# Convolution taps in four loads, leading products first, and a re-ordered queue on every engine of a graph-network kernel

## The chip, the cores and the metric

The kernel runs on all 8 cores of one Trainium2 chip, each with 4 of the 32 graphs and no exchange between cores. The metric is the device time in microseconds of the slowest core. Engines are named as in the profile: PE multiplies matrices, DVE is VectorE, ACT ScalarE, POOL GpSimd, and SP issues transfers.

## What is computed

Two graph layers act on x (32 graphs, 256 nodes, 128 features), each on the rectified layer norm h of its input and added to it. The reference, cut to what matters:

```python
# layer 0, with h in the place of x
xc = transpose(x)
c  = relu(bn(conv1d(xc, conv1_w)))               # width 1
c  = bn(conv1d(c, conv2_w, pad=8))               # 17 taps
x_conv = transpose(relu(c + xc))
s = x @ w_se.T + b_se
A = exp(-dist(s, s)) * mask
x_nmp = A @ relu(x @ w_msg.T + b_msg)
gi, gh = concat(x_conv, x_nmp) @ w_ih.T + b_ih, x @ w_hh.T + b_hh
r, z = sigmoid(gi_r + gh_r), sigmoid(gi_z + gh_z)
out  = (1 - z) * tanh(gi_n + r * gh_n) + z * x
# layer 1
Xp = x @ W_a;  A = Xp @ Xp.T;  A = A / (mag * mag.T)
att = softmax(where(adj > 0, leaky(A), -9e15))
out = elu(att @ x + bias)
```

## The kernel before

The four graphs of a core are b = 0 to 3, in two pairs k = 0 and 1. Every engine has its own queue, written out by hand as a list of calls, and the engines wait for each other by semaphores. An engine takes its calls strictly in the order of that list, so a call that waits holds all that stand behind it.

The second convolution and the gates are done at high precision with operands that are split in two: a value is rounded to fp32r (the high part), and the rest (the low part) is found by a subtraction. A product then takes three matmuls: high weight by high value (L940), high weight by low value (L941), low weight by high value (L942). `product` issues these three in a row:

```python
pe.matmul(out, w_hi, v_hi, start=start, stop=False, skip_group_check=shared)
pe.matmul(out, w_hi, v_lo, start=False, stop=False, skip_group_check=shared)
return pe.matmul(out, w_lo, v_hi, start=False, stop=stop, skip_group_check=shared)
```

The 17 taps are used through even and odd positions: 9 sums of neighbouring taps act on a common input (`c2_sh`, `c2_sl` in weights, slot 0 of `cv_hi`, `cv_lo`), the 8 odd and 9 even taps (`c2_wh`, `c2_wl`) act on differences of neighbours (slots 1 and 2). That is 26 passes of 3 matmuls for each pair. `conv2(k, first, end)` runs passes first to end, so it needs both parts of a weight and of a value before its first matmul. `raw` holds the taps as loaded, `c2_s` the sums. They come in two transfers, taps 0 to 8 (`w_head`) and 9 to 16 (`w_rest`), and all transfers are issued by SP.

The order at the start is: 13 warming matmuls on `ident`; `moments1`, `rstd1_` and `xn1_` (layer norm, DVE, POOL, DVE); `hT_` (two transposes on PE) and `h_cols`; `conv1`, `c1_cols`; `messages` (message and embedding product on PE); `c1_hi`, `c1_lo`, `c1_d`, `d_hi`, `d_lo` (split of the convolution's values); then `conv2(0, 0, 15)`. Graphs 2 and 3 follow with `hT_(2)` and `hT_(3)` in the midst of the convolution of pair 0. `split_bias` on DVE waits for the small transfer of biases, and stands ahead of `xn1_(0)`. The embedding leads to `lrT_`, `dist_operands` and `dist`, its exponential to `edge`, and that to `nmp`. Each graph then has nine gate products (`gate_*`), the state (`gated`, `candidate`, `candidate_tanh`, `keep_`, `new_state`), and `gruT_`. The attention of layer 1 starts with `h2T_`, `h2_cols`, `xp`, `xp_cols`, `scores`, `row_norms`.

Beside its small powers POOL holds subtractions, additions and products of whole tiles, among them `sums_rest`, `d_lo`, `taps_rest(1)`, `gate_rest(1)`, `gate_rest(2)` and `h_rest` of graphs 1 to 3.

Of the kernel before, what the change touches and what calls it, by code (L numbers as in the profile page):

```python
# [7 lines left out]
P = 128  # L8
G = 2
# [9 lines left out]
PASSES = EVEN + ODD + EVEN  # L19
HEAD_TAPS = 9  # L20
HEAD_SUMS = (HEAD_TAPS + 1) // 2
# [18 lines left out]
BANK_HT = (0, 1, 5, 7)  # L40
BANK_CONV1 = (0, 1, 1, 1)
BANK_MSG = (2, 0, 5, 7)
BANK_SIDES = (4, 7)
BANK_DIST = (1, 4, 7, 1)
BANK_NMP = (1, 1, 4, 1)
BANK_COMMON = (1, 2)
BANK_CONV2 = (3, 3)
BANK_HI = (4, 0, 5, 6)
BANK_RZ = (6, 3, 7, 2)
BANK_GRU = (4, 1, 5, 2)  # L50
BANK_H2T = (3, 3, 1, 4)
BANK_XP = (7, 3, 1, 4)
BANK_SCORE = (7, 6, 3, 5, 1, 5, 4, 1)
BANK_IMAG = (4, 6, 5, 3)
BANK_PROB = (3, 6, 7, 5, 1, 7, 4, 6)
BANK_PV = (3, 6, 3, 5, 1, 7, 4, 6)

def build(nc, x, adj, adj_t, small, mid, bias_in, att_in, w_head, w_rest, w_gates, out):
# [6 lines left out]
    with ctx:  # L65
# [25 lines left out]
        g_wh, g_wl = (sb(n, [P, 3, 3 * D], f32r) for n in ("g_wh", "g_wl"))  # L91
        half, eps = sb("half", [P, NT]), sb("eps", [P, NT])
# [24 lines left out]
        dl, dr = two("dl", [P, C], f32r), two("dr", [P, C], f32r)  # L117
# [32 lines left out]
        def ps_rows(n):  # L150
# [4 lines left out]
        small_loaded, mid_loaded, bias_loaded, att_loaded, head_loaded, rest_loaded, gate_loaded = (  # L155
            sem(n) for n in ("small_loaded", "mid_loaded", "bias_loaded", "att_loaded", "head_loaded", "rest_loaded",
                             "gate_loaded"))
        ident_zero, ident_made, eps_made, half_made, pads_made, dist_zero, dist_consts = (
            sem(n) for n in ("ident_zero", "ident_made", "eps_made", "half_made", "pads_made", "dist_zero", "dist_consts"))
        bn_step, gate_step, norms_made, biases_made, bias_split = (  # L160
            sem(n) for n in ("bn_step", "gate_step", "norms_made", "biases_made", "bias_split"))
        sums_split, taps_split, gate_split = sems("sums_split", 2), sems("taps_split", 2), sems("gate_split", 3)
# [6 lines left out]
        conv1_mm, c1_done, c1_hi_done = sem("conv1_mm"), sem("c1_done"), sems("c1_hi_done", B_CORE)  # L169
# [10 lines left out]
        hn_mm, hn_done, rz_mm, in_mm, pos_done = (sem(n) for n in ("hn_mm", "hn_done", "rz_mm", "in_mm", "pos_done"))  # L180
# [1135 lines left out]
```

## Time and profile before

| | |
|---|---|
| time, median of 3 runs | 83.33 us (82.68 to 83.5) |
| the profiled execution | 83.14 us; its slowest core has a span of 81.3 us, the others 79.2 to 80.9 |
| busy share of the span | PE 86%, DVE 79%, ACT 50%, POOL 42% |
| chain that ended last | DVE 32%, PE 32%, ACT 10%, DMA 9% |
| transfers | 5.22 MB, nearly all in the first 20 us |

The span is from a core's first to its last instruction. A busy PE says little here: one fp32r matmul is shown with 0.28 us, while the next starts 0.12 us after it, so it is the starts that are to be read. Each row has its start, then its duration; idle time ahead of it stands in brackets, with what ended it. A weight load is shown apart, as PEld.

### The profile page before, as it was taken

The numbers are of one execution on the slowest core, as the hardware profiler recorded it, in microseconds if no ns is written. First come the engines' busy times: TensorE is split into PE (matmuls) and PEld (weight loads), VectorE is DVE, ScalarE is ACT, GpSimd is POOL, SyncE is SP. The second block draws the span as 40 slices with busy tenths as digits, with TensorE's granted clock in tenths as the row PEclk, the third lists the DMA queues.
The fourth block names the chain that finished last, engine by engine and source line by source line (L and its number), as shares of the span: only waits on it lengthen the run. The fifth ranks groups of instructions, "written<-read, shape, count | busy, mean of one in ns | idle before, by whom it ended". The sixth has DMA issues, their size and how long they took to land.

```text
span 81.3 us, 1554 instructions; the slowest of 8 cores (79.2 to 81.3 us)
## 1 busy us (share of the span) xinstructions
PE 69.8 (86%) x470; PEld 63.2 (78%) x470; DVE 64.1 (79%) x210; ACT 40.4 (50%) x114; POOL 33.9 (42%) x70
## 2 busy tenths in 40 slices
PE   2999895949579999979999899997999988999900
PEld 2999485939459889959999799997997556899700
DVE  5997549999963738597872986699999899999980
ACT  6001617640813175324846215303657989999910
POOL 6038474499990002970230503914003843022660
PEclk9999999999995699999999999999999999999995
DMA  0789999996000000000000000000000000000123
GB/s 13 137 138 257 271 329 260 301 300 257 11 0 0 0 0 0 4 0 0 0 8 0 4 0 0 0 0 0 8 0 0 4 0 0 0 0 0 60 73 133
DMA packets 2604, 5.22 MB, mean 64 GB/s; under 512 B 290, under 2 KB 1700, under 8 KB 2596
## 3 DMA queue, kind: packets, MB, share of 16 engines
q1 hardware_dynamic: 2596, 5.12, 22.4%
q8 instruction: 4, 0.07, 0.3%
q14 instruction: 4, 0.03, 0.1%
HBM read 4.60 MB, written 0.52 MB: 63 GB/s over the span
## 4 chain that ended last, share of the span: by engine, by line
DVE 32%; PE 32%; ACT 10%; DMA 9%; issue 6%; SPq 3%; POOL 3%; DVEq 0%; POOLq 0%; ACTq 0%
DMA raw<-w_rest_dram 9%; PE bank L940 7%; PE bank L942 6%; PE bank L941 6%; DVE g_wl L321 4%; ACT adjT L508 3%; PE bank L1086 3%; DVE xn L784 3%; POOL gru L277 2%; ACT edge L518 2%; DVE xn L780 2%; DVE c_d L229 2%; PE bank L983 2%; PE bank L967 2%; DVE hn L749 1%
## 5 line engine op out<-in xcount | busy, mean ns | idle before, releaser
L940 PE MATMUL bank<-cv_hi,c_wh 128*128 128x256 f32 x34 | 11.0, 323 | 1.1 <-POOL cv_lo L239 1.1
L946 PE MATMUL bank<-ident 128*128 128x128 f32 x46 | 8.9, 363 | 1.5 <-POOL ident L401 1.5
L942 PE MATMUL bank<-cv_hi,c_wl 128*128 128x256 f32 x34 | 10.1, 298 | 0.0
L941 PE MATMUL bank<-cv_lo,c_wh 128*128 128x256 f32 x34 | 10.0, 295 | 0.0
L946 PEld LDWEIGHTS bank<-ident 128*128 128x128 f32 x46 | 8.2, 272 | 1.6 <-POOL ident L401 1.5
L940 PEld LDWEIGHTS bank<-cv_hi,c_wh 128*128 128x128 f32 x34 | 6.8, 201 | 1.3 <-POOL cv_lo L239 1.3
L941 PEld LDWEIGHTS bank<-cv_lo,c_wh 128*128 128x128 f32 x34 | 6.9, 202 | 0.1
L942 PEld LDWEIGHTS bank<-cv_hi,c_wl 128*128 128x128 f32 x34 | 6.9, 202 | 0.0
L940 PE MATMUL bank<-cv_hi,c_sh 128*128 128x256 f32 x18 | 5.4, 298 | 0.8 <-issue 0.8
L239 POOL TENSOR_TENSOR cv_lo<-c_d,cv_hi 128x516 fp32r<-128x516 f32 x2 | 3.3, 1642 | 5.2 <-DVE cv_hi L204 4.1
L942 PE MATMUL bank<-cv_hi,c_sl 128*128 128x256 f32 x18 | 5.1, 284 | 0.0
L941 PE MATMUL bank<-cv_lo,c_sh 128*128 128x256 f32 x18 | 5.1, 283 | 0.0
L940 PE MATMUL bank<-h_hi,g_wh 128*128 128x256 f32 x12 | 3.8, 313 | 1.5 <-DVE g_wl L321 1.5
L277 POOL TENSOR_TENSOR gru<-gru,nn 128x256 f32<-128x256 f32 x2 | 1.8, 888 | 7.8 <-DVE gru L722 4.3
L294 POOL TENSOR_TENSOR msg<-xn,x 128x128 f32<-128x128 f32 x7 | 3.1, 463 | 3.8 <-DVE xn L784 3.7
L373 POOL TENSOR_TENSOR imag<-mag,half 128x2 f32<-128x2 f32 x4 | 2.8, 694 | 4.4 <-ACT adjT L508 4.4
L1090 PE MATMUL bank<-z_t 128*128 128x256 f32 x16 | 4.3, 398 | 0.3 <-ACT z_t L204 0.3
L474 ACT ACTIVATE n_hi<-bank 128x256 fp32r<-128x256 f32 x4 | 1.5, 380 | 5.9 <-PE bank L991 5.9
L1111 PE MATMUL bank<-r_t,raw 128*128 128x128 f32 x32 | 4.4, 281 | 0.0
L367 POOL TENSOR_TENSOR var<-mv,eps 128x2 f32<-128x2 f32 x4 | 0.9, 218 | 8.4 <-DVE mv L743 8.4
L207 ACT ACTIVATE hT<-bank 128x256 f32<-128x256 f32 x3 | 1.1, 383 | 6.4 <-PE bank L951 6.4
L1111 PEld LDWEIGHTS bank<-r_t,raw 128*128 128x128 f32 x32 | 4.1, 191 | 0.1
(168 smaller groups left out, 243.9 us busy)
## 6 DMA issues: line engine op xcount, KB each, us to landing
adjT<-adj_t_dram SPq DMA_DIRECT2D x2, 512.0 KB, 9.9
adj_in<-adj_dram SPq DMA_DIRECT2D x2, 512.0 KB, 11.7
raw<-w_head_dram SPq DMA_DIRECT2D x1, 576.0 KB, 6.2
g_w<-w_gates_dram SPq DMA_DIRECT2D x1, 576.0 KB, 9.7
x_in<-x_dram SPq DMA_DIRECT2D x4, 128.0 KB, 5.5
raw<-w_rest_dram SPq DMA_DIRECT2D x1, 512.0 KB, 7.6
out_dram<-msg SPq DMA_DIRECT2D x4, 128.0 KB, 2.6
mids<-mid_dram SPq DMA_DIRECT2D x1, 130.0 KB, 6.6
```

Source lines behind the costliest of these rows:

```text
L239: eng.tensor_tensor(cv_lo[k][:, 1:3, :, REACH:REACH + H + 1], c1_diff[k][:, :, :, :], cv_hi[k][:, 1:3, :, REACH:REACH + H + 1].bitcast(fp3 ...
L277: eng.tensor_tensor(gru[b][:, :], gru[b][:, :], nn[b][:, :], ALU.add).then_inc(gru_done[b], 1)
L294: eng.tensor_tensor(y_out[b][:, t, :], elu[b][:, t, :], x1[b][:, t, :], ALU.add).then_inc(y_done[b], 1)
L321: eng.tensor_tensor(g_wl[:, gate_parts[part], :], g_w[:, gate_parts[part], :], g_wh[:, gate_parts[part], :].bitcast(fp32), ALU.subtract).t ...
L373: pool.tensor_tensor(imag[b][:, :], mag2[b][:, :], half[:, :], ALU.pow).then_inc(imag_done, 1)
L508: act.activation(adjT[k][:, r, :], ps_cols(BANK_SCORE[NT * b + t]), ACT.Square, accum_out=mag2[b][:, t:t + 1]).then_inc(mag2_done, 1)
L940: pe.matmul(out, w_hi, v_hi, start=start, stop=False, skip_group_check=shared)
L941: pe.matmul(out, w_hi, v_lo, start=False, stop=False, skip_group_check=shared)
L942: return pe.matmul(out, w_lo, v_hi, start=False, stop=stop, skip_group_check=shared)
L946: pe.matmul(bank[:, n, 0:P], ident[:, :], ident[:, :], start=True, stop=True)
L1090: pe.matmul(ps_cols(BANK_SCORE[NT * b + t]), xpT[b][:, t * P:(t + 1) * P], xpT[b][:, :], start=True, stop=True).then_inc(score_mm, 1)
L1111: last = pe.matmul(bank[:, BANK_PV[NT * b + t], 0:D], probT[b][:, m, t * P:(t + 1) * P], h2b[b][:, m, :], start=(m == 0), stop=(m == NT - 1))
```

## The change

Four things are done at once.

1. The taps come in four transfers (taps 0 to 4, 5 to 8, 9 to 12, 13 to 16), with `mids` (the message weights) ahead of them. ACT's queue issues four transfers of its own before anything else: `x_in1`, `smalls`, a new transfer of 16 numbers per row of the first taps into a tile `touched` that nothing reads, and `bias_rows`.
2. `conv2` is split by term: HH (high by high), HL (high weight, low value), LH (low weight, high value). Each call covers one part of the taps and one term, so the HH term needs no low part. `c1_hi` reads PSUM on ACT, beside `c1_cols`.
3. Work moves between DVE, POOL and ACT. POOL keeps subtractions of 384 to 640 elements a row (`even_rest`, `odd_rest(1)`, `gate_rest(1)`, `gate_rest(2)`) and gets `hb_sum(0)`, `c1_d(1)`, `edge_product(0)` and the clearing of `lr`. DVE gets `d_lo` of both pairs, `sums_rest` 0 to 2, `c1_lo(1)`, `edge_product(3)` and `result(3, 0)`. The clearing of `dl` and `dr` (four memsets of 128x512) is dropped, as these tiles now have only the 16 rows that are used.
4. The order of all queues and the PSUM banks are new. The gate sums for r and z no longer share a bank: `hn` is read from the bank into which z is then summed (so `gate_z_h` waits for `hn_done`), and `candidate` waits for `z_t_done`.

```diff
+LOADS = ((0, 5), (5, 9), (9, 13), (13, 17))
+SUM_PARTS = ((0, 3), (3, 5), (5, 7), (7, 9))
+ODD_PARTS, EVEN_PARTS = ((0, 4), (4, 8)), ((0, 5), (5, 9))
...
-            sp.dma_start(c2_w[:, 0:HEAD_TAPS, :], w_head).then_inc(head_loaded, 16)
             sp.dma_start(mids[:, :], mid).then_inc(mid_loaded, 16)
-            sp.dma_start(c2_w[:, HEAD_TAPS:, :], w_rest).then_inc(rest_loaded, 16)
+            for n, taps in enumerate((w_taps0, w_taps1, w_taps2, w_taps3)):
+                sp.dma_start(c2_w[:, LOADS[n][0]:LOADS[n][1], :], taps).then_inc(taps_loaded[n], 16)
...
+            act.dma_start(x_in[1][:, :, :], x[1]).then_inc(x_loaded[1], 16)
+            act.dma_start(smalls[:, :], small).then_inc(small_loaded, 16)
+            act.dma_start(touched[:, :], w_taps0[:, 0, 0:16]).then_inc(touch_loaded, 16)
+            act.dma_start(bias_rows[0:Q + 1:Q, :], bias_in.broadcast_to([2, SE_EVEN])).then_inc(bias_loaded, 16)
...
+            def c1_hi(b):
+                k, g = divmod(b, G)
+                act.wait_ge(conv1_mm, b + 1)
+                act.wait_ge(norms_made, 1)
+                act.activation(cv_hi[k][:, 0, g, REACH:REACH + H], ps_cols(BANK_CONV1[b])[:, 0:N:2], ACT.Relu,
+                               scale=bn_s[:, 0:1], bias=bn_b[:, 0:1]).then_inc(c1_hi_done, 1)
...
             def candidate(b):
                 dve.wait_ge(gq_done, b + 1)
-                dve.wait_ge(in_mm, b + 1)
+                dve.wait_ge(z_t_done, b + 1)
...
+            def conv2_common(k, part, term):
+                pe.wait_ge(c1_hi_done, G * (k + 1))
+                pe.wait_ge(pads_made, 1)
+                pe.wait_ge(sums_split[part], SUMS_LO if term == LH else SUMS_HI)
+                if term == HL:
+                    pe.wait_ge(c1_lo_done[k], 1)
...
-            warm(2, 1)
-            conv2(0, 0, 15)
+            conv2_common(0, 0, HH)
+            conv2_common(0, 0, LH)
+            conv2_common(0, 0, HL)
+            conv2_odd(0, 0, HH)
```

The first place is PE from the first convolution matmul to the transposes of graph 2. Before, three matmuls a pass (15 passes stand ahead of the transposes, the first and the last are shown); in the names, the digit is the pair or graph, `lr0` the embedding sides, `xn12` the normed input of graph 2.

```order
L940 MATMUL bank<-cv_hi0,c2_sh 128x256
L941 MATMUL bank<-cv_lo0,c2_sh 128x256
L942 MATMUL bank<-cv_hi0,c2_sl 128x256
...
L940 MATMUL bank<-cv_hi0,c2_wh 128x256
L941 MATMUL bank<-cv_lo0,c2_wh 128x256
L942 MATMUL bank<-cv_hi0,c2_wl 128x256
L974 MATMUL bank<-ident,lr0 128x128 x2
L951 MATMUL bank<-ident,xn12 128x128 x2
```

After, the same place on PE:

```order
L1024 MATMUL bank<-cv_hi0,c2_sl 128x256 x3
L1024 MATMUL bank<-cv_lo0,c2_sh 128x256 x3
L1024 MATMUL bank<-cv_hi0,c2_wh 128x256 x9
L1024 MATMUL bank<-cv_lo0,c2_wh 128x256 x13
L1000 MATMUL bank<-ident,lr0 128x128 x2
L1024 MATMUL bank<-cv_hi0,c2_sh 128x256 x2
L1024 MATMUL bank<-cv_hi0,c2_wh 128x256 x4
L1024 MATMUL bank<-cv_lo0,c2_wh 128x256 x4
L1024 MATMUL bank<-cv_hi0,c2_wl 128x256 x4
L1024 MATMUL bank<-cv_lo0,c2_sh 128x256 x2
L977 MATMUL bank<-ident,xn12 128x128 x2
```

Three HH matmuls stand ahead of these rows. So 31 matmuls precede `lrT_(0)` and 47 precede `hT_(2)`, where 45 preceded both.

The second place is DVE and POOL at that time, after the change. DVE, from the end of the embedding (eight small instructions on `lr0` and `emb0`) to the norm of graph 2:

```order
L658 BN_STATS stat12<-x_in2 128x6 [waits x_loaded2]
...
L313 TENSOR_TENSOR c2_wl<-raw,c2_wh 128x4x128 [waits odd_split0]
L687 TENSOR_TENSOR c2_s<-raw 128x256 [waits taps_loaded3]
L210 CAST h_hi0<-hT0 128x256 [waits hT_done0]
L210 CAST c2_sh<-c2_s 128x256 [waits sums_split3]
L668 TENSOR_SCALAR xn12<-x_in2,mv12,rstd12 128x128 [waits rstd1_done]
```

And POOL:

```order
L323 TENSOR_TENSOR c2_wl<-raw,c2_wh 128x5x128 [waits even_split0]
L369 TENSOR_TENSOR var12<-mv12,eps 128x2 [waits eps_made,mv1_done]
L372 TENSOR_TENSOR rstd12<-var12,half 128x2 [waits half_made,var1_done]
L313 TENSOR_TENSOR c2_wl<-raw,c2_wh 128x4x128 [waits odd_split1]
L323 TENSOR_TENSOR c2_wl<-raw,c2_wh 128x4x128 [waits even_split1]
L369 TENSOR_TENSOR var13<-mv13,eps 128x2 [waits eps_made,mv1_done]
```

Before, POOL had `d_lo(0)` here, both norms, and only then one subtraction of 128x9x128; DVE had both moments and the embedding ahead of the norm of graph 2.

The third place is PE at the end of the gates. Before:

```order
L1081 MATMUL bank<-ident,hn1 128x128 x2
L940 MATMUL bank<-n_hi3,g_wh 128x256
L941 MATMUL bank<-n_lo3,g_wh 128x256
L942 MATMUL bank<-n_hi3,g_wl 128x256
L1075 MATMUL bank<-ident,gru2 128x128 x2
L940 MATMUL bank<-c_hi3,g_wh 128x256
L941 MATMUL bank<-c_lo3,g_wh 128x256
L942 MATMUL bank<-c_hi3,g_wl 128x256
L1086 MATMUL bank<-c20,mids 128x256
```

After:

```order
L966 MATMUL bank<-c_hi3,g_wh 128x256
L967 MATMUL bank<-c_lo3,g_wh 128x256
L968 MATMUL bank<-c_hi3,g_wl 128x256
L1105 MATMUL bank<-ident,gru2 128x128 x2
L1111 MATMUL bank<-ident,hn1 128x128 x2
L1116 MATMUL bank<-c20,mids 128x256
L1116 MATMUL bank<-c21,mids 128x256
```

The transposes of graph 1 (`hn1`) now stand behind the last gate product instead of two products ahead of it.

## Rows read from the trace of the kernel before

**Rows 1.** Spans and mean granted clock of two of the eight cores.
```profile
core 1: 79.8 us, clock 1.000
core 5: 81.3 us, clock 0.966
```
**Rows 2.** PE's waits on core 5: us in total, times, longest.
```profile
PE bank L940 <- DVE g_wl L321: 1.5, 1, 1.5
PE bank L940 <- POOL cv_lo L239: 1.1, 1, 1.1
PE bank L974 <- DVE lr L684: 0.7, 1, 0.7
PE bank L940 <- DVE c_lo L706: 0.4, 1, 0.4
PE bank L1075 <- POOL gru L277: 0.2, 1, 0.2
```
**Rows 3.** PE in order of time: start, us, line, names, idle before.
```profile
8.07 0.44 PE L951 MATMUL bank<-ident,xn 128*128 128x128 f32 x2
10.04 0.36 PE L964 MATMUL bank<-bias_parts,bias_ones 33*128 33x264 f32 x1 [0.29 <-DMA mids<-mid_dram]
11.83 0.61 PE L946 MATMUL bank<-ident 128*128 128x128 f32 x4
13.26 0.36 PE L940 MATMUL bank<-cv_hi,c_sh 128*128 128x256 f32 x1 [0.82 <-issue]
13.57 0.29 PE L942 MATMUL bank<-cv_hi,c_sl 128*128 128x256 f32 x1
13.69 0.29 PE L940 MATMUL bank<-cv_hi,c_sh 128*128 128x256 f32 x1
20.32 0.38 PE L951 MATMUL bank<-ident,xn 128*128 128x128 f32 x2
60.62 0.28 PE L942 MATMUL bank<-c_hi,g_wl 128*128 128x256 f32 x1
```
**Rows 4.** Core 5 by stretches: busy PE, PEld, DVE, ACT, POOL, clock, DMA.
```profile
22.00:25.00 3.00, 2.07 (x13) 1.81 (x14) 2.18 (x7) 0.63 (x2) 2.22 (x6) 0.93 0.00 0
25.00:28.00 3.00, 3.00 (x16) 3.00 (x16) 1.48 (x5) 0.98 (x2) 0.00 (x0) 0.50 0.00 0
```
**Rows 5.** Core 5 again, during the first loads; the last column is GB/s.
```profile
2.00:2.50 0.50, 0.50 (x4) 0.50 (x4) 0.47 (x2) 0.01 (x1) 0.08 (x2) 1.00 0.99 289
3.50:4.00 0.50, 0.50 (x4) 0.50 (x4) 0.42 (x3) 0.00 (x0) 0.00 (x0) 1.00 0.00 0
5.00:5.50 0.50, 0.50 (x4) 0.50 (x3) 0.50 (x4) 0.00 (x0) 0.20 (x2) 1.00 0.16 18
5.50:6.00 0.50, 0.50 (x5) 0.50 (x4) 0.45 (x5) 0.00 (x0) 0.50 (x1) 1.00 0.90 286
```
**Rows 6.** DVE, POOL and ACT of core 5, in order of time, start.
```profile
5.71 0.42 DVE L641 CAST bias_parts<-bias_rows 1x132 fp32r<-1x132 f32 x2
8.95 0.23 DVE L649 COPY c_s<-raw 128x128 f32<-128x128 f32 x1 [0.94 <-DMA raw<-w_head_dram]
9.34 1.02 ACT L454 ACTIVATE c<-bank,bn_b,bn_s 128x256 f32<-128x256 f32 x2 [0.42 <-POOL bn_b L387]
11.41 1.08 DVE L656 TENSOR_TENSOR c_s<-raw 128x512 f32<-128x512 f32 x1 [1.10 <-DMA raw<-w_rest_dram]
```
**Rows 7.** DVE and POOL of core 5 where their work meets.
```profile
15.52 1.19 DVE L312 TENSOR_TENSOR c_wl<-raw,c_wh 128x1024 fp32r<-128x1024 f32 x1
15.67 2.09 POOL L239 TENSOR_TENSOR cv_lo<-c_d,cv_hi 128x516 fp32r<-128x516 f32 x1 [1.03 <-ACT cv_hi L204]
18.75 0.60 DVE L634 TENSOR_SCALAR xn<-x_in,mv,rstd 128x128 f32<-128x128 f32 x2
19.62 2.84 POOL L312 TENSOR_TENSOR c_wl<-raw,c_wh 128x1152 fp32r<-128x1152 f32 x1
20.00 2.88 DVE L321 TENSOR_TENSOR g_wl<-g_w,g_wh 128x384 fp32r<-128x384 f32 x1
40.17 1.20 POOL L239 TENSOR_TENSOR cv_lo<-c_d,cv_hi 128x516 fp32r<-128x516 f32 x1 [4.15 <-DVE cv_hi L204]
```
**Rows 8.** ACT of core 5: the attention's first row norm, and busy time to 75 us.
```profile
62.54 0.39 ACT L508 ACTIVATE adjT<-bank 128x256 f32<-128x256 f32 x1
sum 15.00, ACT 14.18; mean ACT 4.73
```

More of the change, by code:

```diff
@@ L805, in _ @@
             xn1_(1)
-            tap_sums_head()
+            tap_sums(0)
             sums_rounded(dve, 0)
-            tap_sums_rest()
-            c1_hi(dve, 1)
+            sums_rest(dve, 0)
+            tap_sums(1)
+            c1_d(dve, 0)
+            emb_(0)
             c1_lo(dve, 0)
-            c1_d(dve, 0)
+            odd_rounded(dve, 0)
+            emb_(1)
+            d_lo(dve, 0)
+            embedding(0)
             moments1(2)
-            taps_rest(dve, 0)
-            emb_(0)
@@ L815, in _ @@
-            emb_(1)
+            odd_rest(dve, 0)
+            tap_sums(3)
+            h_rounded(dve, 0)
+            sums_rounded(dve, 3)
+            xn1_(2)
+            tap_sums(2)
             moments1(3)
-            embedding(0)
-            xn1_(2)
+            messages_out(dve, 1)
             h_rest(dve, 0)
-            gate_rounded(dve, 0)
+            h_cols(dve, 2)
+            sums_rest(dve, 2)
             gate_rest(dve, 0)
-            h_cols(dve, 2)
             xn1_(3)
+            h_cols(dve, 3)
@@ L860, in _ @@
-            n_lo_(2)
-            xn2_(0)
-            residual1(1)
-            h2b_(0)
-            moments2(1)
-            conv2_cols(2)
-            c_rounded(dve, 2)
+            h_rounded(dve, 1)
+            h_rounded(dve, 3)
+            edge_product(dve, 1)
+            conv2_cols(0)
+            c1_lo(dve, 1)
+            c_lo_(0)
+            emb_(3)
+            embedding(1)
+            conv2_cols(1)
+            pos_(0)
+            n_lo_(1)
+            c_lo_(1)
+            h_rounded(dve, 2)
@@ L877, in _ @@
             new_state(dve, 2)
-            h2b_(1)
             gated(3)
@@ new lines, in _ @@
+            conv2_odd(0, 1, LH)
+            conv2_even(0, 1, LH)
+            conv1(2)
+            pe.wait_ge(ed_done, 1)
+            messages(2)
+            hT_(3)
+            gate_hn(0)
+            nmp(0)
+            pe.wait_ge(ed_done, 2)
+            conv1(3)
+            conv2_common(0, 3, HL)
+            conv2_common(0, 2, HL)
+            conv2_common(0, 2, LH)
+            conv2_common(0, 1, LH)
+            pe.wait_ge(n_lo_done, 1)
+            gate_r_h(0)
+            conv2_common(0, 3, LH)
@@ L1294 @@
         "att_b": a("L1_gnn_bias").reshape(1, D),
-        "w_head": taps[:, :HEAD_TAPS],
-        "w_rest": taps[:, HEAD_TAPS:],
+        **{f"w_taps{n}": taps[:, first:end] for n, (first, end) in enumerate(LOADS)},
         "w_gates": np.concatenate([g("w_ih").reshape(3 * D, 2, D).transpose(2, 1, 0),
```

661 lines of the change are left out of this document (330 added, 331 removed).

## The prediction

> **What bounds the kernel now.** I read the view of all cores first: core 5 is the slowest with 81.3 us and a mean clock of 0.966, while core 1 ran at full clock and has 79.8 [rows 1]. So a stretch of lowered clock is worth about 1.5 us, and it sits at 24 to 28 us, where the granted clock is 0.50 of 2.4 GHz, behind a stretch in which PE had waited [rows 4].
>
> Next I read PE by the starts of its instructions. From the first convolution matmul at 13.26 to the end of the last gate product (60.62, and 0.12 to the next start: 60.74) it does one thing after another, 0.12 us a matmul [rows 3]. That is 47.5 us. The waits view gives what it idles there: 1.5 + 1.1 + 0.7 + 0.4 + 0.2 = 3.9 us [rows 2]. Taking off the 1.5 us of clock too, 42.1 us of PE work are left, which the change does not touch: the same matmuls are issued in another order. **PE's queue sets the end of this part**, so the time depends on when it starts, how long it idles, and whether its clock falls.
>
> The rest is the attention. The first row norm starts at 62.54, and from 60 to 75 us ACT is busy 14.18 of 15 us [rows 8]. This part is bound by ACT (with DVE beside it) and not by PE; it begins when PE is done with the gates.
>
> The profiled execution took 83.14 us, 1.8 more than its slowest span, and 0.2 less than the median of 83.33. I reckon in it and add 0.2 at the end.
>
> **The start: minus 1.7 us.** Before, the first matmul waited until 13.26 for the low part of the values, which stood on DVE behind the sum of the last taps, and that waited for the load until 11.41 and took 1.08 [rows 6]. With HH first it needs only `c1_hi` and the rounded sums of taps 0 to 4. How early can PE be there? The dropped memsets free DVE sooner (it can start its moments when x lands), but the 13 + 2 warming matmuls are still ahead of the transposes, which on this core are at 8.07 [rows 3]; I leave them there. Then `conv1(1)` ends near 9.65. The message products started at 10.04 after 0.29 of waiting for `mids`, which is now loaded second and is there. The two of them took until 11.83, when the next matmul starts [rows 3], 1.8 us; with 0.1 for the hand-over that is 9.65 + 1.8 + 0.1 = 11.6. Other conditions: ACT needs 1.02 for both `c1_cols` [rows 6] from 9.1, and some 0.6 for both `c1_hi`, to 10.7. So PE starts at **11.6**, 1.66 earlier; bounds 11.2 and 12.6, the latter for a late bias (below).
>
> **The loads.** From 2.0 to 2.5 us they run at 289 GB/s, then fall to 0 at 3.5 and to 18 at 5.0, and are back at 286 from 5.5 [rows 5]. Something about the first transfers costs some 2 us. The touch may take a part of this off the taps' path. What would it be worth? The first taps now only have to be there by about 9.9 us (the head was there at 8.95 with nearly twice the bytes [rows 6]), and the last by about 12, for `odd_rounded(1)`, where the rest came at 11.41 with the same bytes ahead of it. So it is worth 0 to 0.3 us, and I count 0. Its issue costs nothing, since ACT has no work until 7.8.
> The Trainium skill, "DMA: Bandwidth & Descriptors", section "Issuing engines are not separate DMA queues", says that transfers issued by different engines share the same 16 engines and that issuing from several only saves issue time. By it the gap would stand as it is and the touch would give nothing, which leaves the sum as it is.
> A loss is nearer at hand: `bias_rows` is now the fourth of ACT's transfers, behind the touch, and `split_bias` stands ahead of `xn1_(0)`. Before it was issued at 2.09 and used at 5.71 without a wait [rows 6]. If it comes 1 us later, the norms of graphs 0 and 1 come that much later: 0 to 1.0, and I take 0, as it is issued at about the same time.
>
> **Graph 2: plus 2.4 us of idle PE.** This is the term I trust least. While POOL subtracted 1152 elements a row (2.84 us), DVE's `g_wl` of 384 took 2.88 instead of some 0.45, and ended with it; where DVE was first, its 1024 elements took 1.19 and POOL's 516 took 2.09 instead of 1.20 [rows 7]. So two operations on SBUF alone exclude each other. The new order puts POOL's subtractions just ahead of the norm of graph 2. My walk through DVE: `c1_d(0)` from 10.2 to 11.0, `c1_lo`, `odd_rounded(0)` and two `emb_` to 12.0, `d_lo(0)` 0.6 to 12.6. POOL's `even_rest(0)`, 640 elements at 2.84 / 1152 each, is 1.6: to 14.2. The embedding (1.3 before) waits for it: 15.5. `moments1(2)` 0.75, `odd_rest(0)` 0.6 (half of 1.19), tap sums 0.35, `h_rounded(0)` 0.25: 17.4. POOL, which needed those moments, now does `odd_rest(1)` and `even_rest(1)`, 1.26 each, with one DVE cast of 0.25 in between: 20.2. Then `xn1_(2)`, 0.60 [rows 7]: **20.8**, where the transposes were at 20.32 before [rows 3]. PE in the meantime does 31 matmuls (3.7) to 15.3, waits 0.2 for the embedding, does two transposes, 16 matmuls and some hand-overs to 18.4, and idles 2.4. The bounds are 0 (DVE always gets there first: then the norm is done at about 18.3) and 4 (each of its instructions waits for one of POOL's).
> The Trainium skill states this as a lock: "SBUF — State Buffer", section "SBUF: two separate sides", has whichever of DVE and GpSimd starts first hold the shared pair of ports for the whole instruction. The rows on `g_wl` and `cv_lo` agree. The lower end, 0, is what it gives if DVE wins each time.
>
> **Later idle: plus 0.8.** Behind the transposes PE has 21 convolution matmuls (2.5), distances, `conv1(2)` and the messages, so it is at `hT_(3)` near 26.0; by the same walk `xn1_(3)` ends near 26.4. That is 0.4. For the later part, which had 0.7 + 0.4 + 0.2 before [rows 2], I take 0.4: the waits for `lr` and `gru` go, since the gates of graph 0 need only things made before 34 us. Bounds 0 and 3.
>
> **Clock: the same 1.5.** An idle stretch of 2.4 us is longer than that of 1.5 which came before the low clock [rows 2, 4]; core 1 had no fall. With 8 cores and the slowest counting, I take one fall on the slowest.
>
> **Sum for PE:** 11.6 + 42.1 + 2.4 + 0.8 + 1.5 = 58.4, against 60.74: minus 2.3.
>
> **The tail: plus 0.7.** From the end of the gates (61.0 with the last matmul's own time) to the first row norm were 1.54 us [rows 8]. Now the transposes of graph 1 stand behind the last product, and `h2_cols(1)` on ACT behind `update(3)`, so `xp(1)` and `scores` start later: the last product, 0.4 to the transposed tile, 0.4 ACT, 0.45 `xp`, then scores; `candidate_tanh(3)` also stays ahead of `xp_cols(1)`. I get 2.1 us, 0.55 more, and 0.15 for the last two `result` which both run on DVE now. ACT is full from there on, so this is not made up. Its set of instructions is the same (`h2_cols(3)` for `xp_cols(3)`).
>
> Whole change: 2.3 - 0.7 = 1.6, so 83.14 - 1.6 = 81.5, and **81.7** against the median.
>
> **Rivals.**
> *Full clock.* All as above, but no core falls, as on core 1 [rows 1]. The start is dense and PE idles once rather than twice. 81.7 - 1.5 = 80.2.
> *DVE wins the ports.* The norm of graph 2 is done at about 18.3: no idle of 2.4 and no fall: 81.7 - 3.9 = 77.8. Against it: POOL's two subtractions are ready (ACT has rounded their taps by 14) as soon as its norm is done.
> *It only moves.* PE starts 1.7 earlier but the queue behind it is fed as late as before: graph 2's norm is no earlier than it was, as computed, and graph 3's, the gate weights and `c1_cols` may follow suit. Then the 1.7 come back as idle time: 83.2.
> *The lock bites twice (slower).* Between `moments1(3)` and `xn1_(3)` DVE has `h_rest(0)`, `sums_rest(2)` and `gate_rest(0)` on SBUF, while POOL has `edge_product(0)`, `sums_rest(3)` and two `gate_rest`: 1.3 + 0.7 + 2 x 1.0 = 4.0. If DVE gets in one instruction per POOL instruction, `hT_(3)` is some 3.3 later than I say, and all that follows on PE too: 81.7 + 3.3 = 85.0. It decides from 1.6 us of additional idle.
>
> **How the numbers follow.** Chances: forecast 0.38, full clock 0.22, DVE wins 0.08, only moves 0.18, lock twice 0.14. No change can be told within 1%, so 82.5 to 84.2 counts as the same. Faster: the first three with 0.03 off for the forecast's upper edge, 0.65. Same: 0.18 + 0.03 with 0.01 to the next, 0.20. Slower 0.15. The range leaves out the far low case and most of the high one (about 0.2 together): 79.0 to 84.0.
>
> **What would show it.** First L1024 matmul at 11.2 to 12.0 on a core like 5; PE idle ahead of `xn12`'s transposes with DVE as the one waited for, 1.5 to 3 us; a DVE cast or TENSOR_SCALAR near 18 us shown with over 1 us; first row norm 2.1 us behind the last gate product; a bias cast without idle before it. The forecast is wrong if the first matmul is past 13, if PE's later waits sum to over 3 us, or if the ports are not where DVE loses its time.

## The result, and the profile after

| | time, us (median, lowest to highest) | runs |
|---|---|---|
| before | 83.22 (82.68 to 83.5) | 4 |
| changed | 86.56 (85.72 to 86.71) | 4 |

The ratio is 1.037, with a 95% interval of 1.023 to 1.051: the changed kernel is 3.3 us slower. Here and below a median is over all executions, while a ratio with an interval leaves out those that count as slow, because one die is slower than the other at a lower clock or because the time is over 1.5% above the fastest. The forecast was 81.7, with a range that ended at 84.0. The profiled execution took 86.71 us, and its slowest core, core 4, has a span of 84.9.

Spans and granted clocks of the changed kernel, of three cores, against [rows 1]:
```profile
core 0: 79.5 us, clock 0.948
core 4: 84.9 us, clock 0.920
core 5: 82.3 us, clock 0.938
```
Core 0 alone is where the kernel before was. No core ran at full clock throughout. The row of the profile's page with the granted clock, in 40 slices of 2.1 us, shows two stretches with a lowered clock on core 4, where the kernel before has one of two slices:
```profile
PEclk9999858999955555999999999999999999999999
```

**The start is 2.3 us later, not 1.7 earlier** (15.58 on core 4; 12.4 to 16.6 on the eight cores, where the kernel before has 12.4 to 13.5). ACT's queue and DVE, core 4, in order of time: start, duration, engine, line, names, idle before. They answer to [rows 6].
```profile
1.16 0.46 ACTq L550 DMA_DIRECT2D smalls<-small_dram  x1
1.65 0.45 ACTq L551 DMA_DIRECT2D touched<-w_taps_dram  x1
2.14 1.05 ACTq L552 DMA_DIRECT2D bias_rows<-bias_dram  x1
...
8.98 0.45 DVE L675 CAST bias_parts<-bias_rows 1x132 fp32r<-1x132 f32 x2 [4.11 <-DMA bias_rows<-bias_dram]
9.46 0.28 DVE L678 TENSOR_TENSOR bias_parts<-bias_rows,bias_parts 1x132 fp32r<-1x132 f32 x1
9.78 1.11 DVE L668 TENSOR_SCALAR xn<-x_in,mv,rstd 128x128 f32<-128x128 f32 x4
```
The bias rows were issued at the same time as before (2.14 against 2.09), but DVE sat idle 4.11 us for them, where it had not waited at all. Both norms stand behind that cast. The list of DMA issues says what else was slow: the touch (the transfer of 16 numbers per row, 8 KB) took 6.6 us to land, while the 320 KB of the first taps took 6.4.
```profile
touched<-w_taps_dram ACTq DMA_DIRECT2D x1, 8.0 KB, 6.6
raw<-w_taps_dram SPq DMA_DIRECT2D x1, 320.0 KB, 6.4
```
On PE (core 4, against [rows 3]) the late norm comes out as 3.30 us of idle time. From there to the first convolution matmul it is 5.14 us, at a lowered clock (0.58 from 11 to 14 us, further down).
```profile
10.44 0.69 PE L977 MATMUL bank<-ident,xn 128*128 128x128 f32 x2 [3.30 <-DVE xn L668]
15.58 0.60 PE L1024 MATMUL bank<-cv_hi,c_sh 128*128 128x256 f32 x3
24.00 0.66 PE L977 MATMUL bank<-ident,xn 128*128 128x128 f32 x2 [2.30 <-DVE xn L668]
64.13 0.28 PE L968 MATMUL bank<-c_hi,g_wl 128*128 128x256 f32 x1
```

**Graph 2's norm is held up by GpSimd's subtractions.** Its third row, with 2.30 us of idle time, is the pause ahead of the transposes of graph 2. DVE and POOL of core 4 at that place, against [rows 7]:
```profile
21.36 2.50 DVE L668 TENSOR_SCALAR xn<-x_in,mv,rstd 128x128 f32<-128x128 f32 x2 [0.18 <-POOL rstd L372]
...
21.29 1.26 POOL L313 TENSOR_TENSOR c_wl<-raw,c_wh 128x512 fp32r<-128x512 f32 x1
22.51 1.26 POOL L323 TENSOR_TENSOR c_wl<-raw,c_wh 128x512 fp32r<-128x512 f32 x1
```
The norm took 2.50 us instead of 0.60; POOL had started 0.07 us ahead of it, and both of POOL's subtractions ran at their own speed.

**The clock stays low much longer.** Core 4 by stretches, with the columns of [rows 4] (the granted clock is the third number from the right):
```profile
11.00:14.00 3.00, 3.00 (x12) 2.21 (x11) 1.62 (x5) 1.38 (x4) 0.00 (x0) 0.58 1.01 311
14.00:17.00 3.00, 3.00 (x22) 2.61 (x23) 2.45 (x9) 2.87 (x6) 0.31 (x1) 1.00 0.99 327
...
23.00:26.00 3.00, 2.00 (x10) 2.03 (x11) 2.96 (x10) 0.83 (x2) 1.75 (x3) 0.63 0.00 0
26.00:29.00 3.00, 3.00 (x10) 2.10 (x10) 1.16 (x4) 1.01 (x2) 1.04 (x2) 0.50 0.03 8
29.00:32.00 3.00, 3.00 (x13) 2.35 (x12) 0.00 (x0) 0.00 (x0) 1.94 (x3) 0.50 0.00 0
32.00:35.00 3.00, 3.00 (x15) 2.69 (x15) 0.76 (x2) 1.40 (x3) 0.00 (x0) 0.67 0.00 0
35.00:38.00 3.00, 3.00 (x24) 2.92 (x23) 2.19 (x5) 2.59 (x7) 1.10 (x1) 1.00 0.00 0
```
PE has no idle time from 26 to 35 us and still runs at 1.2 GHz for most of it: 10 or 13 matmuls in 3 us, against 24 behind it. All cores but core 0 have such a second stretch.

PE's waits on core 4 are only these two (5.6 us together, the longer one 3.3), the 1.5 for the identity at the start, and small ones in the attention, against [rows 2]:
```profile
PE bank L977 <- DVE xn L668: 5.6, 2, 3.3
```
From the end of the last gate product (64.13 + 0.28 = 64.41) to the first row norm it is 2.1 us, as forecast:
```profile
66.50 0.39 ACT L530 ACTIVATE adjT<-bank 128x256 f32<-128x256 f32 x1
```

### The profile page after: what moved, and what is told of

Same layout as the page of the kernel before. It is cut to its first block, busy times and chain, and to the rows that moved or that the text cites. A ratio compares the mean times of both kernels' runs of the same rounds, so it can differ in the third digit from the quotient of the medians.

```text
span 84.9 us, 1588 instructions; the slowest of 8 cores (79.5 to 84.9 us)
## 1 busy us (share of the span) xinstructions
PE 72.4 (85%) x454; PEld 63.8 (75%) x454; DVE 58.8 (69%) x201; ACT 43.0 (51%) x122; POOL 32.5 (38%) x77
## 4 chain that ended last, share of the span: by engine, by line
PE 53%; issue 16%; ACT 11%; POOL 10%; DVE 7%; DVEq 0%; POOLq 0%
PE bank L1024 19%; PE bank L968 5%; PE bank L967 5%; PE bank L966 5%; ACT edge L540 4%; PE bank L1017 4%; DVE xn L668 3%; PE bank L1009 3%; PE bank L1116 2%; PE bank L993 2%; POOL rstd L372 2%; PE bank L1120 2%; POOL c_wl L323 2%; ACT adjT L530 2%; DVE xn L815 2%
## 5 line engine op out<-in xcount | busy, mean ns | idle before, releaser
L972 PE MATMUL bank<-ident 128*128 128x128 f32 x30 | 6.7, 414 | 1.5 <-POOL ident L410 1.5
L972 PEld LDWEIGHTS bank<-ident 128*128 128x128 f32 x30 | 6.4, 324 | 1.5 <-POOL ident L410 1.5
L977 PE MATMUL bank<-ident,xn 128*128 128x128 f32 x8 | 2.6, 430 | 5.6 <-DVE xn L668 5.6
L1024 PE MATMUL bank<-cv_hi,c_wl 128*128 128x256 f32 x34 | 6.9, 344 | 0.0
L323 POOL TENSOR_TENSOR c_wl<-raw,c_wh 128x640 fp32r<-128x640 f32 (+1 forms) x2 | 2.8, 1422 | 7.9 <-ACT c_wh L210 7.9
L1024 PE MATMUL bank<-cv_hi,c_wh 128*128 128x256 f32 x34 | 5.7, 299 | 0.0
L1024 PE MATMUL bank<-cv_lo,c_wh 128*128 128x256 f32 x34 | 5.3, 289 | 0.0
L1024 PEld LDWEIGHTS bank<-cv_hi,c_wh 128*128 128x128 f32 x34 | 5.0, 206 | 0.0
L1024 PEld LDWEIGHTS bank<-cv_lo,c_wh 128*128 128x128 f32 x34 | 4.5, 189 | 0.1
L668 DVE TENSOR_SCALAR xn<-x_in,mv,rstd 128x128 f32<-128x128 f32 x8 | 4.2, 578 | 0.2 <-POOL rstd L372 0.2
## 6 DMA issues: line engine op xcount, KB each, us to landing
adj_in<-adj_dram SPq DMA_DIRECT2D x2, 512.0 KB, 12.4
```

The costliest lines, as they stand in the source:

```text
L323: eng.tensor_tensor(c2_wl[:, even_parts[part], :], c2_w[:, even_parts[part], :], c2_wh[:, even_parts[part], :].bitcast(fp32), ALU.subtract ...
L668: last = dve.tensor_scalar(xn1[b][:, t, :], x_in[b][:, t, :], mv1[b][:, t, 0:1], rstd1[b][:, t:t + 1], ALU.subtract, ALU.mult)
L972: pe.matmul(bank[:, n, 0:P], ident[:, :], ident[:, :], start=True, stop=True)
L977: last = pe.transpose(bank[:, BANK_HT[b], t * P:(t + 1) * P], xn1[b][:, t, :], ident[:, :])
L1024: last = pe.matmul(out, (w_lo if term == LH else w_hi)[:, m, :], (v_lo if term == HL else v_hi)[:, :, of], start=(start and n == 0), stop= ...
```

## The experiments

The kernel before took 82.75 us beside runs 1 to 4, 82.76 beside runs 5 to 8 and 82.81 beside runs 9 to 12. Where no interval is given, the medians and their spread are compared.

**1. The touch taken out.**
```
-            act.dma_start(touched[:, :], w_taps0[:, 0, 0:16]).then_inc(touch_loaded, 16)
...
-            sp.wait_ge(touch_loaded, 16)
```


> The changed kernel without the transfer of 16 numbers per row (and without SyncE's wait for it at the end); all else as changed. Theory A (the touch holds the bias rows back: both are on ACT's queue, and the bias cast on DVE ended 3.2 us later than before): the cast ends its wait near 6, the transposes of graph 0 start near 8, the first convolution matmul near 13.1 instead of 15.58, and the time is 1.5 to 2.5 us under the 86.6 of the changed kernel, some 84.6. Rival B (the bias rows are late because they are ACT's fourth transfer, or because the loads as a whole stand between 3.5 and 5.5 us, with or without the touch): the cast still ends its wait at 8.5 or later, and the time is within 0.5 of 86.6. Rival C (the start gives its gain back later, since graph 2's norm is no earlier): the cast is early, the first matmul is at 13, and the time is within 0.7 of 86.6.

Measured: 82.98 us, ratio to before 0.999 (0.994 to 1.005), 3.5 under the changed kernel. On core 4 the bias cast starts at 6.39 and the first convolution matmul at 11.87 (11.2 to 12.9 on the eight cores). Spans and clocks of four of its cores:
```profile
core 0: 76.7 us, clock 1.000
core 1: 77.3 us, clock 1.000
core 2: 81.2 us, clock 0.937
core 4: 81.2 us, clock 0.937
```
Theory A holds for its sign and place. The gain is larger than expected (3.5 against 1.5 to 2.5), and the start is 1.2 earlier than I had put it. Not all of the delay is the touch's: without it the cast starts at 5.8 to 7.4 on the eight cores, against 5.7 on every core before, so on core 4 the touch accounts for 2.6 us (8.98 to 6.39) and 0.7 stay. The rows also price the clock: cores 0 and 4 both idle about 3 us for `xn` in all (3.3 and 3.0), but only core 4 falls, and its span is 4.5 us longer, 0.3 of it by a later start.

**2. The bias rows issued ahead of the touch.**
```
-            act.dma_start(touched[:, :], w_taps0[:, 0, 0:16]).then_inc(touch_loaded, 16)
             act.dma_start(bias_rows[0:Q + 1:Q, :], ...).then_inc(bias_loaded, 16)
+            act.dma_start(touched[:, :], w_taps0[:, 0, 0:16]).then_inc(touch_loaded, 16)
```


> The changed kernel with two issues of ACT swapped: the bias rows first, then the touch of 16 numbers per row. Theory A (what stands behind the touch on ACT's queue is held back): the bias cast waits no longer than 6.5 us, as in the run without the touch, and the time is 84.6. Rival D (the touch disturbs all transfers that are under way, on whichever queue and in whichever order): the cast ends its wait 1 us or more later than in the run without the touch, and the time is 1 us or more above that run's. Rival B, as in the run without the touch: no change, 86.6.

Measured: 83.8 us (82.77 to 84.03, 8 runs), 2.7 under the changed kernel. The bias cast of core 4, of this kernel:
```profile
6.06 0.45 DVE L675 CAST bias_parts<-bias_rows 1x132 fp32r<-1x132 f32 x2 [0.84 <-DMA bias_rows<-bias_dram]
```
and the touch still took 6.6 us there. So it isn't the touch's presence that delays the bias (rival D), nor the loads as a whole (the second half of B); it is the place behind the touch in one queue. The first half of B, being ACT's fourth transfer whatever stands ahead, no run tests by itself: in runs 1 and 2 the bias is the third. What speaks for the touch is that it is itself slow, 5.2 to 7.3 us in all kernels here that issue it on ACT's queue. This kernel shows once more that a pause does not settle whether the clock falls: cores 0, 3 and 4 idle 2.31, 2.19 and 2.33 us ahead of graph 2's transposes; core 0 falls (span 80.9), 3 and 4 don't (76.7 both). The 0.8 us above run 1 I can't assign; the executions of the two overlap (82.06 to 85.07 over 13 in run 1).

**3. GpSimd waits for the norm of graph 2.**
```
+            pool.wait_ge(xn1_done, 3)
             odd_rest(pool, 1)
             even_rest(pool, 1)
```


> The changed kernel with one more wait on GpSimd: it begins the two subtractions odd_rest(1) and even_rest(1) only when the norm of graph 2 (xn1_(2)) is done. Theory L (lock: the TENSOR_SCALAR of 2.50 us in which PE sat idle 2.30 waited for GpSimd's two instructions of 1.26): the pair of xn takes about 0.6, PE's idle time ahead of the transposes of graph 2 falls from 2.3 to under 0.7, and the time is 1.6 to 2.5 us lower if PE's clock still falls, and up to 5 lower (81.6) if it is the idle time that brings the second stretch at half clock. Rival M (the norm of graph 2 is late by the queue of DVE, not by GpSimd): the xn still takes over 1.5 us or PE's idle moves into another wait for the same time, and the time is within 0.5 of 86.6. Rival N: the subtractions, 1.5 us later, make PE wait for c2_wl before conv2_odd(0, 1) and conv2_even(0, 1): PE idle of 1 us or more behind the transposes, gain under 1.

Measured: 81.95 us, ratio to before 0.991 (0.986 to 0.996), 4.6 under the changed kernel, with the late bias still in it. DVE and then PE of its core 4:
```profile
20.79 0.60 DVE L669 TENSOR_SCALAR xn<-x_in,mv,rstd 128x128 f32<-128x128 f32 x2 [0.18 <-POOL rstd L372]
...
21.54 0.41 PE L978 MATMUL bank<-ident,xn 128*128 128x128 f32 x2 [0.28 <-DVE xn L669]
```
The norm takes 0.60 again, PE's pause goes from 2.30 to 0.28, and the second stretch at half clock is gone on all eight cores of the profiled execution. The row of the profile's page keeps only the first one (the 7 is the span's last slice):
```profile
PEclk9999955999999999999999999999999999999997
```
Theory L, with the upper gain; M and N are out. PE has one new pause of half a microsecond (busy 2.46 of 3 from 26 to 29 us), and that is for graph 3's norm, not for `c2_wl`.

**4. Eight unread matmuls in PE's pause.**
```
+            warm(8, 2)
             hT_(2)
```


> The changed kernel with 8 matmuls of the identity, whose result nobody reads, put ahead of the transposes of graph 2, into the idle time of 2.3 us; 1.7 us of work at the full clock. Theory K (idle time ahead of these transposes brings the second stretch at half clock, 23 to 33 us, worth about 3.5 to 5 us of PE time): PE stays at full clock behind it on most cores, and the time is 3 to 4.5 us lower, 82 to 83.5. Rival O (the second stretch comes from something else, such as the short fall at 11 to 14 us or what all engines do together): the clock falls at the same place, the transposes are up to 0.5 us later, and the time is 86.6 to 87.2.

Measured: 83.65 us, ratio to before 1.002 (0.997 to 1.008), 2.9 under the changed kernel. The norm still takes 2.53 us. PE and then stretches of core 4:
```profile
22.55 1.95 PE L972 MATMUL bank<-ident 128*128 128x128 f32 x16
24.33 0.38 PE L977 MATMUL bank<-ident,xn 128*128 128x128 f32 x2
...
11.00:14.00 3.00, 3.00 (x9) 1.72 (x7) 1.66 (x4) 2.06 (x6) 0.00 (x0) 0.52 1.04 322
14.00:17.00 3.00, 3.00 (x13) 2.65 (x13) 1.93 (x5) 2.81 (x6) 1.56 (x1) 0.50 0.97 323
...
23.00:26.00 3.00, 3.00 (x27) 2.86 (x25) 2.97 (x12) 0.83 (x2) 1.09 (x3) 1.00 0.01 3
```
The matmuls fill PE's pause and their result is not read, and no core of this execution falls at 23 us any more, where seven did. That speaks for theory K and against O; run 8 repeats it without the late bias. The gain is at the lower end of what I expected. A likely reason, not shown, is the early fall behind the late bias, which is longer here (11 to 18 us on core 4).

**5. Edits 2 and 3 together.**
```
-            act.dma_start(touched[:, :], w_taps0[:, 0, 0:16]).then_inc(touch_loaded, 16)
             act.dma_start(bias_rows[0:Q + 1:Q, :], ...).then_inc(bias_loaded, 16)
+            act.dma_start(touched[:, :], w_taps0[:, 0, 0:16]).then_inc(touch_loaded, 16)
...
+            pool.wait_ge(xn1_done, 3)
             odd_rest(pool, 1)
```

> The changed kernel with two edits at once: the bias rows are issued ahead of the touch, and GpSimd begins odd_rest(1) and even_rest(1) only when the norm of graph 2 is done. Theory A with L and K (the late bias costs the start and brings the early fall of the clock; the lock costs the idle time of 2.3 us ahead of graph 2 and brings the second fall): the first convolution matmul is at 11.6, PE idles under 0.7 us ahead of the transposes of graph 2, no core has a stretch at half clock, the spans are near 76 and the time is 77.5 to 79. Rival P (the two costs hide one another: with an early start PE waits for the norm of graph 2 anyway, because DVE's queue and not PE sets it): idle time of 1.5 us or more there, the clock falls on some cores, and the time is 80.5 or more, no better than about 1 us under the run with the pool wait alone (81.95).

Measured: 78.89 us, ratio 0.950 (0.945 to 0.956). PE of core 4:
```profile
11.52 0.60 PE L1025 MATMUL bank<-cv_hi,c_sh 128*128 128x256 f32 x3
18.04 0.41 PE L978 MATMUL bank<-ident,xn 128*128 128x128 f32 x2 [0.40 <-DVE xn L669]
54.60 0.28 PE L969 MATMUL bank<-c_hi,g_wl 128*128 128x256 f32 x1
```
The start is at 11.5, the pause is 0.40, no core of the profiled execution has a stretch at half clock, and from the first convolution matmul to the end of the last gate product it is 43.2 us: my 42.1 of work and the pauses. Rival P is out. The two costs are nearly independent, as the medians show:

| us | bias behind the touch | bias ahead |
|---|---|---|
| GpSimd doesn't wait | 86.4 | 83.8 |
| GpSimd waits | 81.95 | 78.89 |

**6. The changed kernel again, unaltered.**

> The changed kernel once more, unaltered, on the same chip as the other runs of this call. Expected: 86.5, 3 us above the kernel before. If the cost depends on the chip or the day (rival): within 1.5 us of the kernel before, and then the gains of the other runs are to be read from this number and not from 86.56.

Measured: 86.44 us (83.58 to 87.38, 6 runs), so the cost is the kernel's and not the chip's. The profiled execution is the lowest, 83.58: each of its cores but 0 and 5 has one stretch at half clock, either behind the first transposes or behind those of graph 2, and none has both, as core 4 above. The two that keep the full clock are worth a look:
```profile
core 0: 77.7 us, clock 1.000
core 5: 78.9 us, clock 1.000
```
Their bias casts are late (7.2 and 8.4), and PE idles 2.3 us ahead of graph 2's transposes on both. Yet over the six executions the 8 cores with a mean clock of 1.000 have spans of 77.1 to 79.0, median 78.4, where 28 such cores of the kernel before, beside them, have 78.9 to 79.8, median 79.2. So the two pauses by themselves do not make the changed kernel slower than the kernel before: it is slower on the cores where the clock falls.

**7. The touch reads from x instead of from the taps.**
```
-            act.dma_start(touched[:, :], w_taps0[:, 0, 0:16]) ...
+            act.dma_start(touched[:, :], x[1][:, 0, 0:16]) ...
```


> The changed kernel with the touch reading its 16 numbers per row from x[1] instead of from the first taps; same size, same place in ACT's queue. Theory A1 (its 128 small packets share the 16 engines with the large packets of the taps, and the bias rows queue behind them, wherever the numbers come from): the touch still takes over 5 us to land, the bias cast ends its wait at 7.5 to 9, and the time is that of the changed kernel (86.5). Rival A2 (the first access to the taps' own memory is what is slow): the touch lands in under 4 us, the bias cast does not wait, and the time falls to about 83, as without the touch.

Measured: 85.83 us, ratio to before 1.034 (1.028 to 1.040). On core 4 the touch took 6.0 us to land and the bias cast waited 3.4, until 8.0. Where the 16 numbers come from makes no difference that matters here (A2 is out). A1 fits, but how the packets share the engines is not something that this run shows.

**8. The bias ahead, and the unread matmuls.** Edits 2 and 4 together.
```
-            act.dma_start(touched[:, :], w_taps0[:, 0, 0:16]).then_inc(touch_loaded, 16)
             act.dma_start(bias_rows[0:Q + 1:Q, :], ...).then_inc(bias_loaded, 16)
+            act.dma_start(touched[:, :], w_taps0[:, 0, 0:16]).then_inc(touch_loaded, 16)
...
+            warm(8, 2)
             hT_(2)
```

> The changed kernel with the bias rows ahead of the touch and, in addition, the 8 unread matmuls ahead of the transposes of graph 2; the lock on the norm of graph 2 stays. Theory K (idle time brings the low clock): no core falls behind the transposes, spans all near 77, as on the cores without a fall in the run with the bias ahead (76.6), and the time is 78.5 to 79.5, against 83.8 with the bias ahead alone. Rival O (what falls is set by something else than PE's idle time): several cores still fall, and the time is 82 to 84.

Measured: 79.20 us, ratio 0.956 (0.951 to 0.960). The norm of graph 2 is as slow as in the changed kernel, but no core of the profiled execution falls and the spans are 76.2 to 77.1:
```profile
17.45 2.51 DVE L668 TENSOR_SCALAR xn<-x_in,mv,rstd 128x128 f32<-128x128 f32 x2 [0.18 <-POOL rstd L372]
```
Between run 2 and this one lie 4.6 us, and PE does nothing useful in the pause in either: that is the clock's share. Over all executions, 2 of 48 cores have a mean granted clock under 0.985 here, and 46 of 64 in run 2: this is what shows theory K. With the pause gone as well (run 5) the median core gains 1.5 more (its span is 75.4 instead of 76.9), but the slowest only 0.4 (76.7 instead of 77.1), and the time 0.3.

**9. No touch, GpSimd waits.** Edits 1 and 3 together.
```
-            act.dma_start(touched[:, :], w_taps0[:, 0, 0:16]).then_inc(touch_loaded, 16)
...
+            pool.wait_ge(xn1_done, 3)
             odd_rest(pool, 1)
```

> The changed kernel without the touch and with GpSimd's wait for the norm of graph 2; it differs from the run with the bias ahead and the pool wait (78.9) in the touch alone. If the touch is worth what I forecast (0, since the taps are there before they are needed): the same time within 0.6, first convolution matmul 11.3 to 12. Rival (the touch does its work: without it the gap in the loads at 3.5 to 5.5 us makes the first taps late, DVE's sum or ACT's roundings wait, and PE with them): 1 us or more slower than 78.9, with a DVE or ACT wait for a load of raw before 12 us.

Measured: 78.38 us, ratio 0.943 (0.939 to 0.947). The same as run 5 or half a microsecond better: the touch is worth nothing. The first taps took 5.6 us to land on core 4, with it (run 5) 5.3, and on the four cores compared (0, 3, 4, 7) no rounding or sum waited for them in either.

**10. The kernel before with the touch alone**, on SyncE's queue, ahead of the bias rows.
```
+            sp.dma_start(touched[:, :], w_head[:, 0, 0:16]).then_inc(touch_loaded, 16)
             sp.dma_start(bias_rows[0:Q + 1:Q, :], ...).then_inc(bias_loaded, 16)
```


> The kernel before with the touch alone added: 16 numbers per row of its first taps, on SyncE's queue, ahead of the bias rows (all its loads are on that queue). Theory A1 (the touch is slow and holds the bias back because another queue's large packets run beside it): here nothing large runs beside it, it lands in under 4.5 us, the bias cast waits under 0.7 us, and the time is within 0.6 of the kernel before. Rival A3 (128 small packets are slow on any queue, and what stands behind them is late): the bias cast waits 1.5 us or more, the head of the taps comes 1 us later too, and the time is 1 to 2.5 us above the kernel before.

Measured: 83.53 us, ratio 1.006 (1.002 to 1.010), so 0.2 to 0.8 us slower, about what theory A1 allowed (0.6); where that comes from is not shown. The touch and the bias cast of core 4:
```profile
touched<-w_head_dram SPq DMA_DIRECT2D x1, 8.0 KB, 3.1
...
5.71 0.42 DVE L645 CAST bias_parts<-bias_rows 1x132 fp32r<-1x132 f32 x2
```
The same 8 KB land in 3.1 us (4.0 on core 1) where no second queue has large transfers under way, and the bias cast waits at most 0.4 us (cores 0, 2 and 6) or not at all. A3 is out.
The Trainium skill, "DMA: Bandwidth & Descriptors", section "Queues, rings and completion order", says that each DMA engine takes turns between the queues that have work for it, a packet from one and then one from the other. The landing times fit it, 6.6 us beside the large packets of the other queue against 3.1 without: by this rule a queue of small packets moves at the pace of the other queue's large ones. No run looks at single packets, so the mechanism is argued and not shown.

**11. The bias split put behind the norms of graphs 0 and 1.** The touch stays ahead of the bias rows.
```
-            split_bias()
             xn1_(0)
             xn1_(1)
+            split_bias()
```


> The changed kernel, touch ahead of the bias rows as changed, but DVE's split of the bias put behind the norms of graphs 0 and 1 instead of ahead of them. Theory A (the late bias costs its time through DVE's order alone: the norms stand behind its cast): transposes of graph 0 near 7.3 instead of 10.4, first convolution matmul between 11.6 and 13, no early fall of the clock, and 83.5 to 84.5 us, 2 to 3 below the changed kernel, as with the bias ahead (83.8). Rival (the messages' products need the bias just as soon): first convolution matmul past 13.5 and PE idle ahead of the messages, time over 85.

Measured: 83.09 us (80.93 to 84.04, 7 runs), 3.4 under the changed kernel. DVE of core 4:
```profile
5.45 0.60 DVE L668 TENSOR_SCALAR xn<-x_in,mv,rstd 128x128 f32<-128x128 f32 x2 [0.46 <-POOL rstd L372]
...
7.84 0.45 DVE L675 CAST bias_parts<-bias_rows 1x132 fp32r<-1x132 f32 x2 [0.86 <-DMA bias_rows<-bias_dram]
```
The bias is late still (its cast starts at 7.2 to 9.6 on the eight cores), and on this core it costs nothing: the first convolution matmul is at 10.96. So the late transfer did most of its damage through the order of DVE's queue. Not all: the messages need the bias too, and where it is latest PE waits for it, 1.4 us on core 2 and 1.1 on core 5, whose first convolution matmuls are at 12.16 and 11.52. Core 5 also has an early stretch at half clock (11.5 to 15.5 us), which I had not expected. Start and time came out a little better than expected.

**12. Edits 2, 3 and 11 together.** To the kernel of run 5 comes:
```
-            split_bias()
             xn1_(0)
             xn1_(1)
+            split_bias()
```

> The run with the bias ahead and the pool wait (78.9), with DVE's split of the bias behind the norms of graphs 0 and 1 in addition. DVE's two casts and one subtraction of 0.22 to 0.29 us leave the way of the norms: PE's transposes 0.6 earlier, first convolution matmul at 11.0, and if nothing else sets the end, 78.3. Rival (GpSimd's rstd of graph 1 or ScalarE sets the start, or the norm of graph 2 comes no earlier and PE idles for it instead): within 0.3 of 78.9.

Measured: 77.10 us, ratio to before 0.931 (0.927 to 0.934), the best of this study: 5.7 us under the kernel before and 9.3 under the changed one. I expected 78.3. The start is at 10.5 to 11.0 on all cores, and what is more, it is even, where run 5 had 11.1 to 12.8: the eight spans lie between 74.5 and 75.1, against 75.2 and 76.7. Of the 1.6 us that the slowest core gained, the typical core (median span 74.8 against 75.4) has 0.6; the rest is evenness, and the slowest core counts. What of the new order makes the start even I did not separate.

## Why the prediction was wrong

It was wrong in sign. In the profiled executions, core 4 against core 5 before, PE is done with the gates at 64.25 (64.13 and 0.12 to the next start), against 60.74 before and 58.4 forecast. That is a miss of 5.9, in four terms, of which the tail gave 0.6 back.

- **The start: 4.0 of it.** The step that failed is the late bias, "0 to 1.0, and I take 0, as it is issued at about the same time". I looked at the time of the issue and not at what stood ahead in the queue and beside it. The cast came 3.3 us later than before (1.2 to 3.7 on the eight cores; of the 3.3, 2.6 by the touch, run 1), and the first transposes 3.15 later than the 7.29 on core 5 of run 5, which has the bias in time. The early fall of the clock behind PE's idle 3.30 us added about 1.1 (5.14 us from the first transposes to the first convolution matmul, against 4.0 there, to 11.30). The prediction's own sign of being wrong, a first matmul past 13, came true. With the bias in time the first convolution matmul is at 11.1 to 12.8 (run 5), against 11.6 forecast and 12.4 to 13.5 before: the transposes came earlier than the 8.07 that I kept, and the way from them took 4.0 instead of 3.5, two small misses that cancel.
- **The clock: 2.8 more.** From 15.58 to 64.25 are 48.7 us; without 42.1 of work and 2.3 of idle time 4.3 are left, where I had 1.5. This step failed too: I carried one fall of the kernel before over at its size ("Clock: the same 1.5"). After this pause it lasts 7 to 10 us and not 4. Runs 4 and 8 show that it is PE's idleness which brings it, and run 1 what it costs (4.5 us on core 4 against core 0). With the 1.1 above the clock costs some 5.4 us on core 4, 3.9 more than forecast and more than the 3.6 by which this execution is longer than the one before: the falls decide the sign (run 6). With this term right and the bias in time the forecast would have been 81.7 + 2.8 = 84.5; run 2, which is that case, took 83.8.
- **Graph 2's pause: right (-0.1).** 2.30 us on core 4 against 2.4, and by the cause given: the norm took 2.50 behind POOL's two subtractions, and 0.60 when POOL waited (run 3). In the prediction's reading of [rows 7], DVE's `g_wl` did not end with POOL's subtraction but 0.42 us behind it (22.88 against 22.46), its own length after the wait. The Trainium skill, "SBUF — State Buffer", section "SBUF: two separate sides", says that GpSimd and a DVE instruction in a two-port mode or with two SBUF inputs exclude one another, and that the first to start keeps the ports for its whole instruction. The rows agree: POOL was first by 0.07 us, and the norm ended with POOL's second subtraction (23.86 against 23.77).
- **Later idle time: 0.8 forecast, none seen** ahead of the last gate product on core 4, since a PE at half clock is late for everything (-0.8). Where the clock stays up, it is there: 0.5 us in run 5.
- **The tail: 0.7 forecast, 0.1 measured** (-0.6). From 64.25 to the time of 86.71 are 22.46 us, from 60.74 to 83.14 they were 22.40. The first part is right: 2.1 us to the first row norm (before they were 1.64 from 60.90, where I had put 1.54 from 61.0). But behind the row norm core 4 needs 18.4 us to the end of its span, where core 5 before needed 18.8, so the half microsecond was made up after all, against "ACT is full from there on, so this is not made up". The step "the same matmuls" also missed that eight unread matmuls are gone, six of them in the attention. Whether they gave the time back was not tested.
- **The touch: right that it is worth nothing** (run 9: 78.38 without it, 78.89 with it). This is also what the Trainium skill, "DMA: Bandwidth & Descriptors", section "Issuing engines are not separate DMA queues", would lead one to expect.

Of the rivals, "full clock" needs the bias in time: run 8, which keeps the lock, has spans to 77.1 and a time of 79.2, against 80.2 forecast. "DVE wins the ports", 77.8, is what run 5 made by force (78.9). "The lock bites twice" gave the time nearest to the measured one (85.0), but not by its mechanism: PE had no wait for `xn1_(3)`. My list had no case in which the bias was later than 1 us, and none in which the clock's fall grew.

What stays open: why a pause of 2.2 to 2.3 us brings the fall on one core and not on another of the same execution (nor does the first pause always: in the changed kernel core 6 idled 3.42 us there and did not fall), why the stretch lasts 4, 7 or 10 us, how a queue beside another one delays the touch, and where the 0.8 us between runs 1 and 2 comes from.

## What to carry to other kernels

A transfer that is put ahead of another in a queue is to be priced by what that queue and the other one have under way, and by who stands behind the one that waits for the data; here 8 KB that nobody needed cost 2.7 to 3.5 us, because two norms stood behind a cast of one row. A pause of PE should be given two prices, its length and the clock behind it, and the second can be twice the first; a few unread matmuls in a pause that can't be removed are cheap. Where DVE and GpSimd exclude one another, order the longer, less urgent instructions behind the short one that is waited for, even at the price of a wait; here one such wait gave 4.6 us.

## What the runs showed of the hardware

- An 8 KB transfer of 128 rows took 5.4 to 7.1 us to land on the eight cores of the changed kernel, beside 320 KB on the other queue, and 3.1 to 4.0 on the same queue as all others (run 10).
- Pauses of 2.2 to 2.3 us were followed by stretches at 1.2 GHz of 7 to 10 us during which PE had no idle time, on some cores, and by none on others; behind the pause of 1.5 us before, the stretch was about 4 us. The same kernel fell early on some cores and late on others (run 6).
- Matmuls that nobody reads kept the clock at 2.4 GHz through the pause on all eight cores of the profiled executions (runs 4 and 8).
- Two DVE instructions of 0.60 us together took 2.50 us when two GpSimd subtractions of 1.26 us had started first, and 0.60 when GpSimd waited (run 3).
